# Graph layer with residual and layernorm on one core: the last group's product put off, its fp32 split given to other engines, and part of the normalising moved to GpSimd

**Trace summary.** How to read it: one execution, slowest core, us unless ns; L and a number is a source line. 1 busy time by engine, 2 the same in 40 slices (tenths; PEclk the granted TensorE clock), 3 DMA queues, 4 the chain that set the end, 5 groups by cost and what they waited for, 6 DMA issues and landing times.

```text
span 73.9 us, 1478 instructions
## 1 busy us (share of the span) xinstructions
PE 65.6 (89%) x459; PEld 57.6 (78%) x459; DVE 53.2 (72%) x206; ACT 52.6 (71%) x123; POOL 49.8 (67%) x81
## 2 busy tenths in 40 slices
PE   3998999999999999999999999999999999993000
PEld 1365988989898989898989898989999889992000
DVE  1099989580859594959495959595959779996950
ACT  0607449899077888888888888888884957599730
POOL 5302058099999896969696969696968797562340
PEclk9999999999999999999999999999999999999995
DMA  0989999950000006100700070008000700340744
GB/s 9 288 260 360 342 359 347 351 167 9 0 0 0 0 4 226 63 9 0 257 27 0 0 283 6 9 0 284 0 0 4 279 0 0 119 170 0 274 151 142
DMA packets 9307, 8.87 MB, mean 120 GB/s; under 512 B 466, under 2 KB 9172, under 8 KB 9300
## 3 DMA queue, kind: packets, MB, share of 16 engines
q1 hardware_dynamic: 8880, 8.59, 34.5%
q10 hardware_dynamic: 420, 0.20, 0.9%
HBM read 4.59 MB, written 4.19 MB: 119 GB/s over the span
## 4 chain that ended last, share of the span: by engine, by line
PE 69%; DVE 13%; ACT 8%; DMA 4%; issue 2%; POOL 1%; DVEq 0%; POOLq 0%
PE ps_o L357 23%; PE ps_h L341 18%; PE ps_o L366 15%; PE ps_x L331 9%; ACT xb L271 5%; DMA adj_sb<-in_adj_dram 4%; DVE xb L497 3%; DVE stats L504 3%; ACT std L265 2%; DVE count L442 2%; DVE mv L510 1%; PE ps_o L341 1%; PE ps_o L413 1%; DVE rstd L516 1%; DVE h_lo L434 1%
## 5 line engine op out<-in xcount | busy, mean ns | idle before, releaser
L271 ACT ACTIVATE xb<-xb,shift,rstd 128x128 f32<-128x128 f32 x61 | 25.5, 483 | 3.3 <-POOL shift L223 2.1
L206 POOL TENSOR_TENSOR xb<-xs,bias_sb 128x512 f32<-128x512 f32 x16 | 20.6, 1287 | 3.6 <-issue 3.6
L212 POOL TENSOR_TENSOR xt<-xt,diag_row 128x512 f32<-128x512 f32 x16 | 20.4, 1280 | 2.0 <-ACT diag_row L294 2.0
L497 DVE SCALAR_TENSOR_TENSOR xb<-ps_o,rinv,xb 128x512 f32<-128x512 f32 (+1 forms) x18 | 12.3, 682 | 7.3 <-PE ps_o L366 7.2
L366 PE MATMUL ps_o<-w_diff,xt 128*128 128x128 f32 x128 | 17.2, 275 | 0.0
L366 PEld LDWEIGHTS ps_o<-w_diff,xt 128*128 128x128 f32 x128 | 15.9, 192 | 0.2
L341 PE MATMUL ps_h<-w_sb,xt 128*128 128x128 f32 x120 | 15.8, 275 | 0.0
L341 PEld LDWEIGHTS ps_h<-w_sb,xt 128*128 128x128 f32 x120 | 14.8, 192 | 0.2
L504 DVE BATCH_NORM_STATS2 stats<-xb 128x6 f32<-128x128 f32 x64 | 14.0, 279 | 0.0
L255 ACT ACTIVATE xt<-ps_x 128x512 f32<-128x512 f32 x16 | 9.5, 594 | 5.7 <-PE ps_x L331 5.7
L357 PE MATMUL ps_o<-h_hi,at_hi 128*128 128x512 f32 (+1 forms) x36 | 11.9, 411 | 0.0
(11 more groups left out here) (82 smaller groups left out, 52.4 us busy)
## 6 DMA issues: line engine op xcount, KB each, us to landing
xs<-in_x_dram SPq DMA_DIRECT2D x16, 256.0 KB, 6.0
out_dram<-xb SPq DMA_DIRECT2D x7, 512.0 KB, 2.9
adj_sb<-in_adj_dram SPq DMA_DIRECT2D x1, 256.0 KB, 2.8
out_dram<-xb SPq DMA_DIRECT2D x1, 256.0 KB, 2.1
w_sb<-in_L_gnn_W_dram ACTq DMA_DIRECT2D x1, 128.0 KB, 4.5
out_dram<-xb SPq DMA_DIRECT2D x1, 128.0 KB, 1.9
out_dram<-xb ACTq DMA_DIRECT2D x1, 64.0 KB, 1.9
out_dram<-xb SPq DMA_DIRECT2D x1, 64.0 KB, 1.8
```

Source lines behind the costliest of these rows:

```text
L206: pool.tensor_tensor(xb[:, q, half:half + 2, :, :].rearrange("p b t f -> p (b t) f"), xs[:, g, :, :, :].rearrange("p b t f -> p (b t) f"), ...
L212: pool.tensor_tensor(xt[:, g, :, :, :].rearrange("p b t n -> p b (t n)"), xt[:, g, :, :, :].rearrange("p b t n -> p b (t n)"), diag_row[:, ...
L271: ins = act.activation(xb[:, q, b0 + b, t, :], xb[:, q, b0 + b, t, :], ACT.Identity, bias=shift[:, u, b:b + 1], scale=rstd[:, u, b:b + 1])
L497: dve.scalar_tensor_tensor(xb[:, q, b0:b0 + nb, t, :], mix_bank(u)[:, 0:nb, :], rinv[:, t:t + 1], xb[:, q, b0:b0 + nb, t, :], ALU.mult, AL ...
```

**Timings so far.**

- time, median of 3: 75.93 us (75.92 to 77.88)
- the profiled execution: time, span: 75.83 us, 73.9 us
- granted TensorE clock in that execution, mean: 0.988
- TensorE busy: 65.6 us (89%)
- VectorE busy: 53.2 us (72%)
- ScalarE busy: 52.6 us (71%)
- GpSimd busy: 49.8 us (67%)
- output store of 128 KB, issue to landing: 1.9 us

**Computes.**

```python
h0 = einsum('bnf,fg->bng', x, W[0]);  h1 = einsum('bnf,fg->bng', x, W[1])
m = adj > 0
A = softmax(where(m, e[0][cumsum(m.reshape(-1)) - 1].reshape(adj.shape), -9e15), axis=1)
out = einsum('ij,bjg->big', A * eye, h0) + einsum('ij,bjg->big', A * (1 - eye), h1) + bias
return layernorm(x + out)          # over the last axis, no gain or offset
```

**Change tried.** TensorE now follows tables of which group is transposed and multiplied after which unit: from unit 7 on, some units have no transposes or no products between them. The products of group 15 come after unit 13 and before unit 14; before, they were in unit 11. For that group ScalarE copies the product out of PSUM twice (`h_hi` and a plain fp32 copy `h_last`), and GpSimd subtracts the two in SBUF (`split_last`, two operations of 128 x 256); VectorE no longer does it. Units 16 and 17 multiply with `h_lo` last and wait for GpSimd's split there. GpSimd's bias sums of groups 10 to 15 are spread over units 8 to 11 and end with unit 11; they ended with unit 13. GpSimd normalises one batch of each of units 12 to 16, by multiply and add with the shift, each behind the forming of the shifts; before, it normalised one batch of unit 16 by subtract and multiply with the mean. ScalarE normalises the others. VectorE's inversion for a unit comes behind the next unit's statistics from unit 14 on.

```diff
--- before.py
+++ after.py
@@ -99,6 +99,8 @@
         xt = sb("xt", [P, NG, GB, T, P])
         h_hi = sb("h_hi", [P, NQ, T, QB, F], f32r)
         h_lo = sb("h_lo", [P, NQ, T, QB, F], f32r)
+
+        h_last = sb("h_last", [P, T, GB, F])
         stats = sb("stats", [P, NU, QB, 6])
         mv = sb("mv", [P, NU, QB, 2])
         std = sb("std", [P, NU, QB])
@@ -134,6 +136,7 @@
         at_ps_ok, at_hi_ok, at_lo_ok = sem("at_ps_ok"), sem("at_hi_ok"), sem("at_lo_ok")
         xt_done, xt_ready = sem("xt_done"), sem("xt_ready")
         h_done, h_hi_ok, h_lo_ok = sem("h_done"), sem("h_hi_ok"), sem("h_lo_ok")
+        h_last_ok, last_lo_ok = sem("h_last_ok"), sem("last_lo_ok")
         biased, z_ready, mixed, summed = sem("biased"), sem("z_ready"), sem("mixed"), sem("summed")
         bn_done, var_ok, std_ok, rstd_ok, shift_ok = sem("bn_done"), sem("var_ok"), sem("std_ok"), sem("rstd_ok"), sem("shift_ok")
         neg_mean_ok = sem("neg_mean_ok")
@@ -145,13 +148,30 @@
 
         T_HEAD, H_HEAD = 5, 4
 
-        EARLY = 12
+
+        T_AT = dict(zip((0, 1, 2, 3, 4, 5, 6, 8, 9, 11, 13), range(T_HEAD, NG)))
+        H_AT = dict(zip((0, 1, 2, 3, 4, 5, 6, 7, 9, 10, 12, 14), range(H_HEAD, NG)))
+        Z_AT = dict(zip((0, 1, 2, 3, 4, 5, 6, 7, 9, 10, 12, 13), range(H_HEAD, NG)))
+
+        ADD_AT = {u: (u + 2,) for u in range(8)}
+        ADD_AT.update({8: (10, 11), 9: (12,), 10: (13,), 11: (14, 15)})
+
+        EARLY = 11
+
+        LATE = 11
+
+        BY_POOL = (12, 13, 14, 15, 16)
+
 
         KEEP = 3
 
-        LATE = 12
-
         BANK = (0, 3, 2, 1)
+
+        def on_act(u):
+            return UNITS[u][3] - (u in BY_POOL)
+
+        def by_pool(u):
+            return sum(v < u for v in BY_POOL)
 
         def mix_bank(u):
             return ps_o[BANK[u % 4]]
@@ -169,12 +189,15 @@
                 sp.dma_start(xs[:, g], x_v[g]).then_inc(x_in[g], 16)
             for q in range(NQ - 1):
                 sp.wait_ge(normed_s, T * (q + 1))
+                if by_pool(T * (q + 1)) > 0:
+                    sp.wait_ge(normed_p, by_pool(T * (q + 1)))
                 sp.dma_start(out_v[q], xb[:, q]).then_inc(stored, 16)
             q = NQ - 1
             sp.wait_ge(normed_s, LAST - 1)
+            sp.wait_ge(normed_p, by_pool(LAST - 1))
             sp.dma_start(out_v[q][:, 0:2], xb[:, q, 0:2, :, :]).then_inc(stored, 16)
             sp.wait_ge(normed_s, LAST)
-            sp.wait_ge(normed_p, 1)
+            sp.wait_ge(normed_p, by_pool(LAST))
             sp.dma_start(out_v[q][:, 2:4, 0], xb[:, q, 2:4, 0, :]).then_inc(stored, 16)
             sp.wait_ge(normed_v, 2)
             sp.dma_start(out_v[q][:, 3, 1], xb[:, q, 3, 1, :]).then_inc(stored, 16)
@@ -222,11 +245,21 @@
                 pool.wait_ge(rstd_ok, u + 1)
                 pool.tensor_tensor(shift[:, u, 0:nb], neg_mean[:, u, 0:nb], rstd[:, u, 0:nb], ALU.mult).then_inc(shift_ok, 1)
 
-            def normalise(u, b):
+            def normalise(u):
                 q, t, b0, nb = UNITS[u]
-                pool.wait_ge(rstd_ok, u + 1)
-                pool.tensor_scalar(xb[:, q, b0 + b, t, :], xb[:, q, b0 + b, t, :], mv[:, u, b, 0:1],
-                                   rstd[:, u, b:b + 1], ALU.subtract, ALU.mult).then_inc(normed_p, 1)
+                b = nb - 1
+                pool.wait_ge(shift_ok, u + 1)
+                pool.tensor_scalar(xb[:, q, b0 + b, t, :], xb[:, q, b0 + b, t, :], rstd[:, u, b:b + 1],
+                                   shift[:, u, b:b + 1], ALU.mult, ALU.add).then_inc(normed_p, 1)
+
+            def split_last():
+                q, half = (NG - 1) // 2, 2 * ((NG - 1) % 2)
+                pool.wait_ge(h_hi_ok, NG)
+                pool.wait_ge(h_last_ok, 1)
+                for t in range(T):
+                    ins = pool.tensor_tensor(h_lo[:, q, t, half:half + 2, :], h_last[:, t, :, :],
+                                             h_hi[:, q, t, half:half + 2, :].bitcast(fp32), ALU.subtract)
+                ins.then_inc(last_lo_ok, 1)
 
             pool.wait_ge(bias_ok, 1)
 
@@ -237,12 +270,17 @@
             for g in range(H_HEAD):
                 scale_by_diagonal(g)
             for u in range(NU - 1):
-                if u + 2 < NG:
-                    add_bias(u + 2)
-                if H_HEAD + u < NG:
-                    scale_by_diagonal(H_HEAD + u)
+                for g in ADD_AT.get(u, ()):
+                    add_bias(g)
+                if u in Z_AT:
+                    scale_by_diagonal(Z_AT[u])
+                if u == 13:
+                    split_last()
                 shift_of(u)
-            normalise(LAST - 1, 0)
+                if u == 13:
+                    normalise(12)
+                if u in BY_POOL and u != 12:
+                    normalise(u)
 
         @block.scalar
         def _(act):
@@ -258,6 +296,9 @@
                 q, half = g // 2, 2 * (g % 2)
                 act.wait_ge(h_done, g + 1)
                 act.activation(h_hi[:, q, :, half:half + 2, :], h_bank(g)[0][:, :, :, :], ACT.Copy).then_inc(h_hi_ok, 1)
+
+            def copy_h_last():
+                act.activation(h_last[:, :, :, :], h_bank(NG - 1)[0][:, :, :, :], ACT.Copy).then_inc(h_last_ok, 1)
 
             def deviation(u):
                 nb = UNITS[u][3]
@@ -270,7 +311,7 @@
                 for b in bs:
                     ins = act.activation(xb[:, q, b0 + b, t, :], xb[:, q, b0 + b, t, :], ACT.Identity,
                                          bias=shift[:, u, b:b + 1], scale=rstd[:, u, b:b + 1])
-                if nb - 1 in bs:
+                if bs[-1] == on_act(u) - 1:
                     ins.then_inc(normed_s, 1)
 
             act.wait_ge(params_ps_ok, 3)
@@ -299,23 +340,32 @@
 
             act.activation(sqrt_col[:, :], eps_col[:, :], ACT.Sqrt)
 
-            for u in range(NU):
-                if T_HEAD + u < NG:
-                    copy_xt(T_HEAD + u)
+            for u in range(14):
+                if u in T_AT:
+                    copy_xt(T_AT[u])
                 if 1 <= u <= LATE + 1:
                     deviation(u - 1)
-                if H_HEAD + u < NG:
-                    copy_h_hi(H_HEAD + u)
+                if u in H_AT:
+                    copy_h_hi(H_AT[u])
                 if 1 <= u <= LATE:
-                    normalise(u - 1, range(UNITS[u - 1][3]))
-                if u > LATE + 1:
-
-                    half = UNITS[u - 2][3] // 2
-                    normalise(u - 2, range(half))
-                    deviation(u - 1)
-                    normalise(u - 2, range(half, 2 * half))
+                    normalise(u - 1, range(on_act(u - 1)))
+
+            normalise(11, range(2))
+            deviation(12)
+            normalise(11, range(2, 4))
+            copy_h_hi(NG - 1)
+            copy_h_last()
+            deviation(13)
+            normalise(12, range(on_act(12)))
+            deviation(14)
+            normalise(13, range(2))
+            deviation(15)
+            normalise(13, range(2, on_act(13)))
+            normalise(14, range(on_act(14)))
+            deviation(16)
+            normalise(15, range(on_act(15)))
             deviation(LAST)
-            normalise(LAST - 1, range(1, 2))
+            normalise(16, range(on_act(16)))
             q = NQ - 1
             act.wait_ge(normed_v, 1)
             act.dma_start(out_v[q][:, 2, 1], xb[:, q, 2, 1, :]).then_inc(stored, 16)
@@ -343,14 +393,22 @@
 
             def mix(u):
                 q, t, b0, nb = UNITS[u]
-                pe.wait_ge(h_lo_ok, 2 * q + (b0 + nb) // 2)
+                groups = 2 * q + (b0 + nb) // 2
+                pe.wait_ge(h_lo_ok, min(groups, NG - 1))
+                order = ((at_hi, h_hi), (at_hi, h_lo), (at_lo, h_hi))
+                if groups == NG:
+
+                    pe.wait_ge(h_hi_ok, NG)
+                    order = ((at_hi, h_hi), (at_lo, h_hi), (at_hi, h_lo))
                 if u == 3:
 
                     pe.wait_ge(h_lo_ok, 3)
                 if u >= 4:
                     pe.wait_ge(summed, u - 3)
                 n = 0
-                for a, h in ((at_hi, h_hi), (at_hi, h_lo), (at_lo, h_hi)):
+                for a, h in order:
+                    if groups == NG and h is h_lo:
+                        pe.wait_ge(last_lo_ok, 1)
                     if u == 0 and a is at_lo:
                         pe.wait_ge(at_lo_ok, 1)
                     for s in range(T):
@@ -419,11 +477,13 @@
             pe.wait_ge(w_diff_ok, 1)
             pe.wait_ge(at_hi_ok, 1)
             for u in range(NU):
+                if H_AT.get(u) == NG - 1:
+                    h_products(NG - 1)
                 mix(u)
-                if T_HEAD + u < NG:
-                    transposes(T_HEAD + u)
-                if H_HEAD + u < NG:
-                    h_products(H_HEAD + u)
+                if u in T_AT:
+                    transposes(T_AT[u])
+                if H_AT.get(u, NG - 1) < NG - 1:
+                    h_products(H_AT[u])
                 mix_diagonal(u)
 
         @block.vector
```

(8 more changed lines are left out.)

**Outcome.** The kernel now needs 1.2% more time.

The changed kernel took 76.84 us (median of 4, 76.77 to 76.92) against 75.97 before, a ratio of 1.0117 (95% interval 1.0089 to 1.0146). The profiled execution took 76.77 us, with a span of 75.0.

A forecast was written before the change was run, and what follows sets the result against it. TensorE bounds the loop, VectorE sets the end. An earlier last addition alone saves 1 to 1.3 us, but GpSimd's tail makes the last store 0.7 us later, partly offset, taken as 0.5: 76.4 us, range 74.8 to 77.2.

The forecast's parts named there:

- the prediction's own rival: GpSimd's tail: a batch costs 0.47 us, the chain ends 1.7 us earlier, time 75.0 us; no separate chance given.
- TensorE's end: Last matmul of the loop: work only reordered, so it should still end near 67.2 us.
- the wait that the prediction had: Late in the loop: GpSimd's split of group 15, ending near 66.0, holds TensorE for some 0.5 us.
- GpSimd's tail: Behind the split: four shifts at about 0.5 and five batches at 0.81, 6.0 us, ending at 72.0; last store 0.7 later.
- The saving: VectorE's last addition: alone, the change would start it near 67.9 instead of 69.17 and save 1 to 1.3 us.
- three reasons: For VectorE's earlier last addition: late product, one split less, less waiting for ScalarE's roots; together 1 to 1.3 us.
- the late product: Group 15's products behind unit 13: units 12 and 13 mixed about a microsecond earlier.
- one split less on VectorE: Group 15's split leaves VectorE for GpSimd; part of the 1 to 1.3 us, no size of its own.
- the third reason: VectorE is held up less by ScalarE's roots; part of the 1 to 1.3 us, no size of its own.

**Why the time came near the forecast, by another way.**

**The forecast was met by luck.** It was 76.4 us (74.8 to 77.2): the last additions come 1 to 1.3 us earlier, but a serial tail of work on GpSimd takes back more than that, so the kernel gets 0.5 us slower. The measured 76.84 us against 75.97 has another cause: the setup, which the change doesn't touch, ran 2.06 us longer, since TensorE reached its full pace late. From the loop's first matmul to the end of the span ("the loop and tail") the changed kernel was faster, 58.2 us against 59.1. What the change itself does came nearest to the prediction's own rival: if a batch costs GpSimd 0.47 us, the time is 75.0. A batch took 0.45, and where the pace rose early the changed kernel took 74.48 to 74.87 us.

**The measured loss is the setup's, and not the change's.** In the profiled one of the first four executions TensorE's matmuls ran at half the pace until about 9.9 us instead of about 4.0, and the loop began at 16.84 instead of 14.78. The setup's code is the same in both. The same kernel, run again, took 74.48, 74.77 and 74.87 us in three executions and 76.70 and 76.94 in two; its profile of 74.48 us shows the full pace from the warm-up on. Like for like the change makes the kernel 1.4% faster (0.9861, 0.9836 to 0.9886), not 1.2% slower. That the other three of the first four were late for the same reason is inferred from their times, as only one of them has a trace.

**What the pace tells.** In the first 4 us of both kernels warm-up matmuls of 512 columns begin every 0.43 us, which is 1.2 GHz if a column takes a cycle; three later ones begin every 0.21 us where the pace is full (0.81 us for the three), which is 2.4 GHz, and every 0.43 where it is not (1.49 us). TensorE had begun at 1.17 us in every trace, with the same matmuls; what differed is when the pace doubled: about 4.0 us before, about 9.9 after. In the six other traces it was between about 4.2 and 5.5 in five, and near 7 in one, that of the kernel before with five more warm-up matmuls. The granted clock of the profile reads 1.00 over 4 to 8 us in both, so here the durations must be read and not that column. The Trainium skill, "TensorE: Matmul & The Clock Gate", section "What's actually happening", says that the activity window behind the gate runs freely and doesn't start over with the kernel, so that the moment of the rise differs from run to run. The traces agree that it differs: one kernel, the same matmuls, a rise inside the warm-up in one execution and near 9.9 us in another. They do not agree on how far: the same section of the Trainium skill gives a variation of 500 ns either way, and here the two moments lie some 5.7 us apart; the measurement decides. Why the rise came so late in that execution is not shown.

**TensorE's end.** The prediction had the last matmul end near 67.2 us, as before, plus some 0.5 us of waiting for GpSimd's split; it ended at 69.87. Of the 2.70 us, 2.06 are the setup, which the prediction took as fixed. The other 0.6 is the wait that the prediction had: counted from the loop's first matmul the last one ends at 53.0 us in all four profiles with GpSimd's split, and at 52.4 in all four without it.

**GpSimd's tail was mis-sized.** It was priced at five batches of 0.81 us, from the one batch that the kernel before gave GpSimd. They measured 0.45 each, so the chain from the end of the split (67.71) to the last batch (72.12) took 4.4 us instead of 6.0. The mechanism is there, but small. The last store but one waits for GpSimd's last batch, is issued at 72.19 and takes 0.37 us, so that the last store, whose batch VectorE had ready at 72.45, is issued at 72.61: 0.16 behind it, where before it was 0.03 (71.67, 71.70). The prediction had the last store 0.7 us later than before for this; counted from the loop's first matmul it came 1.15 us earlier. With four of the five batches given back to ScalarE the hold was gone, but ScalarE's last root came later and the loop and tail took 0.3 us longer, 58.4. The prediction's rival gave as a reason that the batch of 0.81 us ran beside VectorE's work; that reason is not borne out, as the batch at 71.67 ran beside VectorE's last two and took 0.45 as well.

**The saving was sized right, and one of its three reasons makes most of it.** The prediction had the last addition 1.3 us earlier, by the late product (units 12 and 13 are mixed earlier), by one split less on VectorE, and by less waiting for ScalarE's roots. From the loop's start it did come 1.29 us earlier (53.10 against 54.39). With the order of groups of before and the split on VectorE, so with the third reason alone and GpSimd's batches kept, it came 1.11 earlier (53.28), and the loop and tail took 58.0 us, against 59.1 before. VectorE's waits for roots fell there from 1.3 us to 0.4. Two waits went, of 0.36 and 0.52 us, which are 0.88 of the 1.11. The first stood at the inversion for unit 11, directly behind that unit's statistics; the changed code (`EARLY = 11`) also puts this inversion behind the addition of unit 12, which the description of the change doesn't say. The second stood at the inversion for unit 14: ScalarE began that root 0.57 us after the statistics, behind four batches; with three it was 0.21, and VectorE now asks after the next statistics rather than before them. How much each of the two does for this second wait is not fully separated. But in the changed kernel with the four batches back on ScalarE the root again came 0.60 us behind the statistics and the last addition as early as without (53.07), so VectorE's later asking seems to be enough.

**The late product pays only without its split.** With the split on VectorE and the product late, the loop and tail took 57.7 us, 0.3 less than with the order of before; with ScalarE's copy and GpSimd's split, 58.1 to 58.2. So the move of the split costs 0.4 us. Little of it comes through TensorE's wait: without that wait TensorE ended 0.55 us earlier, but the last addition came only 0.06 earlier, as VectorE's split of 0.68 us filled the time. The rest lies behind the last addition. GpSimd's batches stand behind its split, and without the split the last one ended 0.28 us earlier, VectorE's last two batches took 0.60 us instead of 0.67, and the last store followed them by 0.03 instead of 0.17. Some 0.1 us behind the issue of that store is not explained.

Left open: executions of some 3.4 us more (five of the kernel before at 79.2, three with ScalarE's batches at 78.4) have no trace. Whether a late rise is as frequent in both kernels is not shown: executions some 2 us above the lowest group were four of four and two of five for the changed kernel, and one of four, two of 15 and two of seven for the one before. And the loop and tail of each variant rest on one profile, that of the changed kernel on three (58.1, 58.1, 58.2, one of them with more warm-up matmuls) and that of the one before on two (59.1, 59.2, likewise); the differences of 0.3 and 0.4 us between variants are to be read with that.

**What to carry to other kernels.**

Before a difference of a per cent or two is put down to a change, compare the two traces where the change does nothing: here a stretch of unchanged code was 2.06 us longer, and hid a saving of 1 us. Where two engines hand small results to and fro in a tail, ask for the result after other work, and keep long operations of the producer from standing ahead of its short one; with one batch of each of five units given to a third engine, that was worth 1.1 us. Moving a split to a less busy engine cost 0.4 us, most of it not at the wait that the trace names but in that engine's later work, which the last stores wait for: after a wait is taken away, see how much earlier the end came and not only the engine that waited. A price taken from one operation holds for that operation: a batch took 0.81 us by subtract and multiply, and 0.45 by multiply and add.

**What the runs showed of the hardware.**

- The pace of the first matmuls doubles at a moment that differs between executions of one kernel: near 4.2 us in one trace of the changed kernel, near 9.9 in another, worth 2.24 us of 75. Five more warm-up matmuls did not settle it: the kernel before with 14 of them took 76.64 to 78.05 us, with a rise near 7 us in its profile.
- GpSimd took 0.81 us for 128x128 with subtract and multiply, with mean and inverse deviation as scalars, in both profiles of the kernel before, and 0.44 to 0.45 with multiply and add, with inverse deviation and shift, in all six profiles of the changed kernel and its variants. One of these left GpSimd only the batch of unit 16, as in the kernel before, so the place in the kernel doesn't make the difference. Whether the operations or the operands do was not tried.
- VectorE's last two batches of 128x128 took 0.67 to 0.68 us in the three profiles where a batch of GpSimd ran beside them for some 0.35 us, and 0.60 in the five where it had ended or overlapped by 0.12 at most. No run separates the cause.
